# Moving eight weighing sets of an attention pipeline by one slot

**Profiler page.** The page is one execution under the profiler, slowest core; times in us unless marked ns, Lnnn a source line. Parts: engine busy times, 40 slices in busy tenths (PEclk is TensorE's granted clock), DMA queues, the critical chain, the costliest instruction groups (busy, mean ns, idle before and its releaser), DMA issues.

```text
span 397.0 us, 9145 instructions; the slowest of 8 cores (394.8 to 397.0 us)
## 1 busy us (share of the span) xinstructions
PE 378.5 (95%) x3172; PEld 318.0 (80%) x3172; DVE 262.4 (66%) x1029; ACT 229.9 (58%) x762; POOL 241.1 (61%) x221
## 2 busy tenths in 40 slices
PE   7799999799998998999999999989999999999996
PEld 6456796588887987798898889877879998888885
DVE  4887638798989788746444645676783699971202
ACT  2687619999888968659526648657674441111100
POOL 2496965889765638878415437787778755950000
PEclk9999988999999999999999999999999999999999
DMA  7814364132501001543301001130411133400002
GB/s 212 245 30 105 109 142 124 55 105 64 152 2 54 2 2 54 157 137 107 107 0 55 2 2 54 54 107 2 82 54 54 54 107 106 140 21 1 0 9 98
DMA packets 9661, 29.51 MB, mean 74 GB/s; under 512 B 1168, under 2 KB 1552, under 8 KB 9616
## 3 DMA queue, kind: packets, MB, share of 16 engines
q1 hardware_dynamic: 9472, 28.91, 25.0%
q10 hardware_dynamic: 144, 0.02, 0.0%
HBM read 27.87 MB, written 1.05 MB: 73 GB/s over the span
## 4 chain that ended last, share of the span: by engine, by line
PE 80%; DVE 6%; POOL 6%; issue 4%; ACT 3%; DVEq 0%; ACTq 0%; POOLq 0%
PE t_mm L72 15%; PE t_mm L74 14%; PE t_mm L73 14%; PE t_mm L856 9%; PE t_sc L846 4%; PE t_o L866 4%; POOL t_probs L1333 3%; PE t_sc L72 3%; PE t_sc L74 3%; PE t_sc L73 3%; PE t_o L900 3%; POOL w_lo L165 3%; ACT t_probs L1033 2%; PE t_mm L780 2%; DVE t_masked L1176 1%
## 5 line engine op out<-in xcount | busy, mean ns | idle before, releaser
L1333 POOL TENSOR_TENSOR t_probs<-t_probs,t_recip 128x512 f32<-128x512 f32 x96 | 103.2, 1079 | 63.0 <-DVE t_recip L1183 62.5
L165 POOL TENSOR_TENSOR w_lo<-stage,w_hi 128x512 fp32r<-128x512 f32 x74 | 100.6, 1379 | 23.9 <-DVE w_hi L158 17.4
L1033 ACT ACTIVATE t_probs<-t_masked,t_neg_max 128x128 f32<-128x128 f32 (+1 forms) x256 | 106.1, 419 | 6.8 <-DVE t_neg_max L1176 4.4
L1176 DVE CUSTOM_DVE_ANT_0 t_masked<-t_sc,mask 128x128 f32<-128x128 f32 (+1 forms) x256 | 67.3, 318 | 7.8 <-issue 7.7
L72 PE MATMUL t_mm<-turned_hi,w_hi 128*128 128x256 f32 x240 | 71.1, 296 | 1.4 <-DVE turned_lo L1122 1.4
L74 PE MATMUL t_mm<-turned_hi,w_lo 128*128 128x256 f32 x240 | 68.1, 284 | 0.0
L73 PE MATMUL t_mm<-turned_lo,w_hi 128*128 128x256 f32 x240 | 68.0, 284 | 0.0
L856 PE MATMUL t_mm<-identity,t_probs 128*128 128x128 f32 x384 | 58.4, 279 | 6.2 <-POOL t_probs L1333 4.9
L856 PEld LDWEIGHTS t_mm<-identity,t_probs 128*128 128x128 f32 x384 | 43.5, 141 | 19.5 <-POOL t_probs L1333 10.4
L1017 ACT ACTIVATE t_probsT<-t_mm 128x512 f32<-128x512 f32 x62 | 36.8, 594 | 33.0 <-PE t_mm L856 32.0
L1033 ACT ACTIVATION_READ_ACCUMULATOR t_probs<-t_masked,t_neg_max 128x1 f32 x256 | 48.8, 191 | 0.0
(11 more groups left out here) (168 smaller groups left out, 785.4 us busy)
## 6 DMA issues: line engine op xcount, KB each, us to landing
stage<-in_weights SPq DMA_DIRECT2D x37, 512.0 KB, 3.7
stage<-in_ctxT SPq DMA_DIRECT2D x4, 512.0 KB, 4.0
t_rows<-in_rows SPq DMA_DIRECT2D x2, 768.0 KB, 5.9
l_c_sb<-in_ctx SPq DMA_DIRECT2D x4, 256.0 KB, 6.6
x_cur<-in_x SPq DMA_DIRECT2D x4, 256.0 KB, 7.0
t_r<-in_ctx SPq DMA_DIRECT2D x2, 512.0 KB, 6.6
out<-t_probsT SPq DMA_DIRECT2D x3, 256.0 KB, 2.1
t_r<-in_rows SPq DMA_DIRECT2D x1, 512.0 KB, 7.7
```

The lines of the kernel that those rows point to most:

```text
L165: pool.tensor_tensor(lo, source(self.stage(n)), as_f32(hi), ALU.subtract).then_inc(self.lo_done, 1)
L1033: last = act.activation(probs[:, t % RING, cols], masked[:, t % RING, cols], ACT.Exp, scale=-1.0, bias=neg_max[:, t % RING, n:n + 1], accu ...
L1176: last = dve.tensor_tensor_reduce(out=masked[:, t % RING, cols], in0=sc[t % TOGETHER][:, cols], in1=mask, scale=-1.0, scalar=-MASKED, op0= ...
L1333: pool.tensor_tensor(p, p, recip[:, t % RING, 0:H].unsqueeze(2).to_broadcast([P, H, BANK // H]), ALU.mult).then_inc(scaled, 1)
```

**Old kernel.**

| what | value |
|---|---|
| time, median of 3 | 397.18 us |
| span of the profiled execution (slowest core) | 397.0 us |
| its own cores | 394.8 to 397.0 us |
| PE busy | 378.5 us, 95% |
| DVE, POOL, ACT busy | 262.4, 241.1, 229.9 us |
| chain that ended last | PE 80%, DVE 6%, POOL 6%, issue 4%, ACT 3% |
| PE waiting for POOL's scaled probabilities | 4.9 us in 9 waits |
| DVE copy of turned probabilities (L1190) | 674 ns mean, x34 |
| transposes of probabilities (L856) | 58.4 us, x384 |

**Computes.**

```
q = hidden @ Wq; k = encoder @ Wk; v = encoder @ Wv        # per head
attn = softmax(einsum('bhtd,bhsd->bhts', q, k) * scale + mask)
out = einsum('bhts,bhsd->bhtd', attn, v)                   # "weighing"
x = norm(out @ Wo + bo + x)                                # layer 1; layer 2 has a gate and no norm here
...
out = gelu(norm(out @ Wo + bo + x) @ W1 + b1) @ W2 + b2    # layer 3
```

**Change tried.** It alters one table. The first four entries stay. Of the other twenty, five move one slot earlier (17, 29, 53, 61, 65) and three one slot later (35, 43, 79), so that all stand at multiples of four. No job, engine assignment or buffer changes.

```diff
-WEIGHED_AT = [-9, -4, -1, 4, 8, 12, 17, 20, 24, 29, 32, 35, 40, 43, 48, 53, 56, 61, 65, 68, 72, 76, 79, 84]
+WEIGHED_AT = [-9, -4, -1, 4] + [4 * n for n in range(2, 22)]
```

**Outcome.** Run time went up by 2.0%.

The changed kernel takes 405.16 us (median, 404.94 to 405.73) where the kernel before takes 397.18 us: 2.0% slower, ratio 1.0199 with a 95% interval of 1.0187 to 1.0211. The profiled execution took 405.28 us, its slowest core 403.4 us from the first to the last instruction.

A forecast was written before the change was run, and what follows sets the result against it. The prediction took TensorE, busy for 95% of the span, to bound the kernel. It summed 397.2 + 1.5 (slot 36) - 0.3 (norm) = 398.4 us, with a range of 397.1 to 399.6 us.

The forecast's parts named there:

- the move 35 to 36: Slot 36: weighing now just ahead of the output projection, which waits for the low part; projection 1.5 us later.
- the wait itself, 1.5 us forecast: Slot 36: output projection starts near 157.55 instead of 156.04, an idle stretch of 1.5 us on TensorE.
- the path on VectorE: Slot 36: VectorE copies turn 33 first, 0.67 us, then makes the low part, 0.67 us; signals some 0.1.
- the turn done at 156.1 us: Slot 36: turn of tile 33 waits for GpSimd until 155.63 and is done at about 156.1.
- 0.3 us given back in the norm: Norm behind slot 36's output projection: maxima of the next tiles come about 1 us sooner, some 0.3 us had back.
- the sets that move earlier: Five sets, probabilities long turned; TensorE waits for the same GpSimd event: zero, give or take 0.5 us in all.
- 79 to 80 changes nothing large: The last move, slot 79 to 80: claimed to change nothing large, with no term of its own in the sum.
- slot 44: Same closeness is harmless: a value projection between weighing and output projection covers most of 186.20 to 190.20.

**Why the prediction was wrong.**

**The outcome and its main cause.** Forecast were 398.4 us, with 397.1 to 399.6 us as the range; measured were 405.16 us against 397.18 us. The main cause is the move of one weighing set from slot 35 to 36: with it alone undone the kernel took 399.99 us, so it accounts for 5.4 of the 8 us. About half of that is waiting, above all 2.08 us in which TensorE has nothing to do before the output projection that reads the set's result. The other half is TensorE's clock: with that wait filled by useless products, and the projection starting no earlier, the time fell by 2.7 us (1.7 to 3.6 by the intervals). The moves of 65 and 79 make the other 2.5 us, and the remaining five cost nothing: with those three undone the ratio to before was 0.9998 (0.9986 to 1.0009).

| part of the 8 us | by | us |
|---|---|---|
| 35 to 36, waiting | 5.4 less 2.7 (core 1's trace: 2.3) | 2.7 |
| 35 to 36, lower clock | filling the wait | 2.7 |
| 65 to 64, waiting | core 1: net delay of what follows (the waits grew by 1.0) | 0.9 |
| 79 to 80, waiting | core 1: net delay of what follows | 0.6 |
| 65 and 79, the rest of 2.5 us (lower clock near 260 to 270 us) | difference | 1.0 |
| the other five moves | all three above undone | 0.0 |

These come from separate runs and traces and add up to 7.9 us, as two of them are differences. The moves of 65 and 79 were undone only together with that of 35; their own shares are read from traces.

**Right: where it would happen and which way.** The forecast named the move 35 to 36, the output projection in slot 36 and, as what it would wait for, the low part of the set's result, which VectorE makes. That is the wait that appeared.

**Wrong in size: the wait itself, 1.5 us forecast.** On core 1 at full clock in both kernels the projection moved from 154.49 to 156.91 us; less 0.1 us by which this core was late just before (149.39 for 149.30 us), that is 2.3 us. The step that failed was the path on VectorE: the forecast let it copy turn 33, the transpose just ahead, as soon as that was done, and then make the low part. But VectorE was not waiting for the turn, which on core 7 was finished by about 154.9 us. It was busy until about 155.6 us with the masked maxima of the two next tiles, 1.7 us that its program has at the head of slot 36; the copy began 0.8 us after the turn had ended. A smaller slip is that the forecast had the turn done at 156.1 us where its row (start 155.63, 0.66 us long) ends at 156.3. The forecast listed that the maxima come sooner, but as a gain.

**Wrong: 0.3 us given back in the norm.** The forecast had the norm behind the output projection come that much sooner, as VectorE is through with the maxima earlier. The wait of the transpose behind it went from 0.84 to 0.76 us, 0.1 us. Output projection, sum, norm and transpose form one chain, so a delay at its head is passed on whole. With the value projection put between the weighing and the output projection, the 2.08 us vanished and 5.17 us appeared before that transpose, 1.7 us of them because two steps of the norm took 1.48 and 1.66 us for 0.72 and 0.75; the kernel became 2.3% slower than before.

**Missing: the clock.** The forecast priced idle time as idle time and had no term for the clock. Before, from 150 to 160 us, core 1 was busy for 8.69 us of 10 at a granted clock of 1.00. After, it was busy for 6.4 us; seven of eight cores fell to half clock (1.2 instead of 2.4 GHz) around the end of the wait. On core 7 the 128x512 products took 0.63 instead of 0.39 us and the mean clock of two 10 us stretches was 0.80 and 0.86. Nine useless products in the wait kept the clock at 1.00 on all eight cores there. With the set back in slot 35, and with the value projection put into the wait, it was 1.00 there on all eight too. The Trainium skill (TensorE: Matmul & The Clock Gate, Part 1, "What's actually happening") says that the reduced clock is the resting state and that activity releases it; the runs agree, as the clock there was 1.00 with the wait filled and fell to half on seven cores without. Core 1 had the same wait of 2.08 us and kept its clock, so the idle time makes the fall likely, not certain, and with eight cores the time follows whichever falls most. Why core 1 was spared stays open.

**Wrong: the sets that move earlier "for zero, give or take 0.5 us".** Four of five did cost nothing. For 65 to 64, which cost 0.9 us of waiting, the forecast looked only at TensorE, which waits for the same event, GpSimd's scaled probabilities, either way. But the event moved: the weighing set now stands between the scores and a turn, ScalarE must copy that turn before its next exponentials, and it waited 1.36 instead of 0.34 us. The same page of the Trainium skill (section "Architectural detail: the array is 16× 32×32, not 1× 128×128") calls ScalarE's queue strictly first in, first out; this trace agrees.

**Wrong: "79 to 80 changes nothing large".** A transpose of probabilities lost the weighing set that stood ahead of it as cover and waits 0.8 us for its PSUM bank, which VectorE still reads; what follows is 0.6 us later.

**Right: slot 44.** The set moved from 43 to 44 has its output projection in the same slot too, but a value projection stood between them already; no wait appeared, and with this move kept and 35, 65 and 79 undone the time was that of before.

**What to carry to other kernels.**

Before a step that heads a chain is moved by one slot, follow the whole chain to its last reader and read every engine's own program order in the new slot: here 1.7 us of maxima and a 0.65 us copy stood ahead of a 0.68 us subtraction, and useful work moved to cover one wait uncovered one of 5.17 us. A regular pattern in a schedule was worth nothing in itself here: five of eight moves to it were free and three cost 8 us. When TensorE is to gain an idle stretch of a microsecond or two in a stretch that already has small waits, price it twice, once as waiting and once as clock, and take the slowest core, not the typical one.

**What the runs showed of the hardware that was not expected.**

In the changed kernel no idle stretch where the granted clock fell was longer than 2.08 us; three of 0.83, 0.72 and 2.08 us lay within 7 us, between short transposes and 32-row scores. Seven of eight cores fell, one did not, with the same waits. Products of identity by identity in place of the idle time kept the clock up on all of them: nine products, 2.17 us long, cost nothing and brought 2.7 us. With another order of the same work the idle stretch was 5.17 us, and all eight cores fell. Near 270 us, waits of 0.68 and 1.21 us were followed by a fall on two of eight cores of the changed kernel, on one of eight with nine products of filling, on four of eight with 18, and on three of eight with the set back in slot 35.

One product of identity by identity, 128x128 in 32-bit floats, is carried out as two: 9 issued show as 18 in the trace and 18 as 36, while the four transposes of a turn, of the same size and type, show as four. That is why the longer filling took 4.18 us instead of about 2.

The Trainium skill (TensorE: Matmul & The Clock Gate, Part 4, "PE-mode transpose") says that transpose mode does not count as activity in the same way as products do; no run here separates the transposes' part in the fall from that of the idle time.
